# Attention scores of a recurrence by one fp32 product, routing work at step ends, and idle products on TensorE

## The diff under test

The scores are one fp32 product of `Tf` with an fp32 `vrep_ws` in place of three fp16 products, and ScalarE makes `Tf` first. The order of the small products changes so that each wait is for what comes first. VectorE's routing work is split in two: some stays ahead of the scans, the rest goes behind the step's last scan, in part one step earlier. TensorE gets two bursts of six products of 512 columns, one ahead of the last transposes of the attention and one behind them, and in steps without a unit three idle products of 448 columns in place of one of 384. The idle products now wait for `t1_ready`.

```diff
@@ -58,6 +58,8 @@
 EPS = 1e-5
 WS = 64.0
 WARM = 384
+ALONE = 448
+BURST = 512
 
 NODES = 64
 NODE_H = (np.log(22.0) - np.log(1e-8)) / (NODES - 1)
@@ -114,6 +116,7 @@
         w13 = sb("w13", [P, D])
         vcol = sb("vcol", [P, 1])
         vrep = sb("vrep", [P, P])
+        vrep_ws = sb("vrep_ws", [P, P])
 
         def parts(name, n):
             return [sb(f"{name}_{i}", [P, n], F16) for i in range(2)]
@@ -194,6 +197,7 @@
         u1 = sb("u1", [P, E])
         mask1 = sb("mask1", [P, E])
         negone = sb("negone", [P, 1])
+        ones16 = sb("ones16", [P, BURST], F16)
         el = sb("el", [P, E])
         es = sb("es", [P, 1])
         ers = sb("ers", [P, 1])
@@ -218,6 +222,7 @@
         ld_x = [sem(f"ld_x{g}") for g in range(4)]
         prep = sem("prep")
         b2_zero = sem("b2_zero")
+        ones_set = sem("ones_set")
         pads, init = sem("pads"), sem("init")
         xt_ps, xt_sb, xt_sb_act, fg_ps, f_sb, g_sb, hh_ps, hh_sb = (
             sem(n) for n in ("xt_ps", "xt_sb", "xt_sb_act", "fg_ps", "f_sb", "g_sb", "hh_ps", "hh_sb"))
@@ -231,6 +236,7 @@
         h1_done, h2_done = sem("h1_done"), sem("h2_done")
         split, f1_hi, f1_lo = sem("split"), sem("f1_hi"), sem("f1_lo")
         projected = sem("projected")
+        vws = sem("vws")
         t1_ready = sem("t1_ready")
         tf_ready = sem("tf_ready")
         t2_ready = sem("t2_ready")
@@ -331,6 +337,7 @@
             pool.dma_start(bvc[:, :], bv.rearrange("(p o) -> p o", o=1)).then_inc(ld_bias, 16)
             pool.dma_start(gam[:, :], gamma.partition_broadcast(DH)).then_inc(ld_bias, 16)
 
+            pool.memset(ones16[:, :], 1.0).then_inc(ones_set, 1)
             pool.memset(acc[1][:, :], 0.0).then_inc(stored, TS)
             for t in comb:
                 pool.memset(t[:, :], 0.0).then_inc(pads, 1)
@@ -455,8 +462,8 @@
                     normalise(i - 3)
 
             def tanh_of_item(p):
+                act.activation(Tf[p][:, :], psA[p][:, 0:W5], ACT.Tanh, scale=1 / WS).then_inc(tf_ready, 1)
                 act.activation(Tp[0][p][:, :], psA[p][:, 0:W5], ACT.Tanh, scale=1 / WS).then_inc(t1_ready, 1)
-                act.activation(Tf[p][:, :], psA[p][:, 0:W5], ACT.Tanh, scale=1 / WS).then_inc(tf_ready, 1)
 
 
             def gelu_of_unit(k, jp, jb, u):
@@ -503,7 +510,7 @@
 
                             act.wait_ge(stored, jb)
                         act.copy(acc[par][:, :], psT[:, 0:P]).then_inc(copied, TS)
-                    if early and i == 4:
+                    if early and i == 3:
                         act.wait_ge(xn_ps, jb + TS)
                         act.copy(xnT[0][par][:, :], psT[:, 0:P]).then_inc(xnT_done, TS)
                     if early and i == 8:
@@ -608,6 +615,13 @@
                     mm = pe.transpose(bank[7][:, u * P:(u + 1) * P], hn[b % 2][:, u, :], ident)
                 mm.then_inc(ht_ps, 1)
 
+            def idle_burst():
+
+                pe.wait_ge(pt_sb, B)
+                pe.wait_ge(ones_set, 1)
+                for _ in range(6):
+                    pe.matmul(bank[2][:, 0:BURST], ones16[:, 0:P], ones16[:, :], start=True, stop=True)
+
             project_fg(0)
             for i in range(B + 4):
                 if i < 3:
@@ -618,6 +632,8 @@
                     transpose_t1(i - 3)
                 if 0 <= i - 2 < B:
                     context(i - 2)
+                if i == B + 3:
+                    idle_burst()
                 if 0 <= i - 4 < B:
                     transpose_h(i - 4)
                 if i == 0:
@@ -628,15 +644,18 @@
                     project_out(i - 2)
 
 
+            idle_burst()
             pe.wait_ge(pads, 3)
             pe.wait_ge(h1_done, B)
             pe.wait_ge(h2_done, B)
             pe.wait_ge(exp_done, 2 * B)
             pe.wait_ge(split, SPLITS)
-
-
-            PRODUCTS = [(0, 0), (1, 0), (0, 1)]
+            pe.wait_ge(vws, 1)
+
+
+            PRODUCTS = [(0, 0), (0, 1), (1, 0)]
             ALL_PRODUCTS = PRODUCTS + [(1, 1)]
+            FIRST_PART, SECOND_PART = [(0, 0), (1, 0)], [(0, 1), (1, 1)]
 
             def product(out, weight, data, start, stop, which=PRODUCTS):
 
@@ -645,7 +664,7 @@
                                    stop=(stop and n == len(which) - 1))
                 return mm
 
-            w2w, w3w, w13w, vw, nvw = ([t[:, :] for t in w] for w in (w2p, w3p, w13p, vp, nvp))
+            w2w, w3w, w13w, nvw = ([t[:, :] for t in w] for w in (w2p, w3p, w13p, nvp))
 
             def h_parts(k, i, steps):
 
@@ -653,13 +672,13 @@
 
             product(psA[1][:, 0:W5], w2w, h_parts(0, 0, WIN), True, True).then_inc(projected, 1)
 
-            warm_in = hp[0][:, 0:WARM // B, :].rearrange("p t b -> p (t b)")
+            warm_in = hp[0][:, 0:ALONE // B, :].rearrange("p t b -> p (t b)")
 
             def early_work(i, par, jb):
                 if i == 0:
                     pe.wait_ge(t2_done, jb + TS)
                     pe.transpose(psT[:, 0:P], t2T[:, :, :].rearrange("p b t -> p (b t)"), ident).then_inc(tok_ps, TS)
-                if i == 3:
+                if i == 2:
                     pe.wait_ge(xn_done, jb + TS)
                     pe.transpose(psT[:, 0:P], xn[:, :], ident).then_inc(xn_ps, TS)
                 if i == 5:
@@ -688,39 +707,37 @@
 
                         relu = [bc(C16[p][:, :, 1]), bc(R2[p][:, :])]
                         pe.wait_ge(r1_ready, n)
-                        product(in5(psA[p][:, 0:W5]), w3w, relu, False, False, ALL_PRODUCTS[:2])
-
-                        if k == 0 and i == 1:
-
-                            pe.wait_ge(t2_ready, 1)
+                        product(in5(psA[p][:, 0:W5]), w3w, relu, False, False, FIRST_PART)
+
+                        pe.wait_ge(t2_ready, n)
                         product(psS[p][:, 0:W4], nvw, [Tp[j][1 - p][:, B:W5] for j in range(2)], True, False)
 
                         pe.wait_ge(r2_ready, n)
-                        product(in5(psA[p][:, 0:W5]), w3w, relu, False, True, ALL_PRODUCTS[2:]).then_inc(projected, 1)
+                        product(in5(psA[p][:, 0:W5]), w3w, relu, False, True, SECOND_PART).then_inc(projected, 1)
                     if chain:
 
                         if first:
 
-                            pe.wait_ge(tf_ready, 1)
+                            pe.wait_ge(t1_ready, 1)
                         product(psA[q][:, 0:W5], w2w, h_parts(k, i + 1, WIN), True, False)
                     if chain and not first:
 
-                        pe.wait_ge(g_ready, n)
                         pe.wait_ge(f_ready, n)
+                        if n == 1:
+                            pe.wait_ge(g_ready, 1)
                         pe.matmul(psS[p][:, 0:W4], fold_w, GF[1 - p][:, :], start=False, stop=False)
 
-                        tanh4 = [Tp[j][p][:, 0:W4] for j in range(2)]
-                        pe.wait_ge(t1_ready, n + 1)
-                        product(psS[p][:, 0:W4], vw, tanh4, False, False, PRODUCTS[:2])
+                        pe.wait_ge(tf_ready, n + 1)
+                        pe.matmul(psS[p][:, 0:W4], vrep_ws[:, :], Tf[p][:, 0:W4], start=False, stop=True).then_inc(score_ready, 1)
                     if chain:
                         product(in5(psA[q][:, 0:W5]), w13w, [bc(h) for h in h_parts(k, i, 1)],
                                 False, False)
+
                     if chain and not first:
-                        pe.wait_ge(t2_ready, n + 1)
-                        product(psS[p][:, 0:W4], vw, tanh4, False, True, PRODUCTS[2:]).then_inc(score_ready, 1)
-
-                    if chain and not first:
-                        pe.matmul(psA[p][:, 64:64 + WARM], w2w[0], warm_in, start=True, stop=True)
+                        pe.wait_ge(t1_ready, n + 1)
+                        for _ in range(1 if unit else 3):
+                            cols = WARM if unit else ALONE
+                            pe.matmul(psA[p][:, 64:64 + cols], w2w[0], warm_in[:, 0:cols], start=True, stop=True)
 
                     _, before, _ = (experts_step(k, base, i - 1, k > TILES) if i else
                                     experts_step(k - 1, base - TS, TS - 1, k - 1 > TILES))
@@ -770,6 +787,7 @@
                 dve.wait_ge(xt_ps, g + 1)
                 dve.tensor_copy(xT[:, 2 * g:2 * g + 2, :].rearrange("p b s -> p (b s)"), bank[g][:, :]).then_inc(xt_sb, 1)
             dve.wait_ge(ld_w, 16 * 4)
+            dve.tensor_scalar(vrep_ws[:, :], vcol[:, 0:1].to_broadcast([P, P]), WS, None, ALU.mult).then_inc(vws, 1)
             dve.tensor_copy(vrep[:, :], vcol[:, 0:1].to_broadcast([P, P])).then_inc(prep, 1)
             dve.tensor_tensor(w13[:, :], w1[:, :], w3[:, :], ALU.add).then_inc(prep, 1)
 
@@ -890,7 +908,6 @@
             dve.wait_ge(init, 9)
 
             dve.tensor_copy(GF[1][NODES:P, :], g_init[NODES:P, :]).then_inc(g_ready, 1)
-            dve.wait_ge(tf_ready, 1)
             dve.wait_ge(t1_ready, 1)
             dve.tensor_tensor(Tp[1][1][:, :], Tf[1][:, :], Tp[0][1][:, :], ALU.subtract).then_inc(t2_ready, 1)
```

(50 more changed lines are left out.)

## The computation

```python
def step(carry, ht):                       # 256 steps, batch 8, D = 128, window of 5
    H_prev, H_prev_tilde = carry
    temp = jnp.tanh(H_prev @ W1 + (ht @ W2)[:, None, :] + H_prev_tilde @ W3)
    w_t = jax.nn.softmax(temp @ v, axis=1)
    ht_hat = jnp.sum(H_prev_tilde * w_t, axis=1)
    ht_tilde = ht + jax.nn.relu(ht_hat)
    H_prev = jnp.concatenate([H_prev[:, 1:, :], ht[:, None, :]], axis=1)
    H_prev_tilde = jnp.concatenate([H_prev_tilde[:, 1:, :], ht_tilde[:, None, :]], axis=1)
    return ((H_prev, H_prev_tilde), ht_tilde)

x = conv_attention(x)                      # per image: softmax(f g^T) hh, projected, + x
t = to_tokens(x)
t = t + recurrence(layernorm(t))
t = t + experts(layernorm(t))              # router, softmax, top 2 of 8, gelu(x W1 + b1) W2 + b2
```

## The kernel as it stood

| What | Value |
| --- | --- |
| median of 3 runs | 588.93 us |
| the profiled execution's own time, its span | 588.87 us, 587.1 us |
| busy share of the span: PE, PEld, DVE, ACT, POOL | 93%, 72%, 72%, 70%, 14% |
| granted TensorE clock, 20 to 137 us | 0.50 |
| granted TensorE clock, 137 to 139, 139 to 141, 150 to 572 us | 0.50, 0.96, 1.00 |
| idle time of PE just before its starts at 82.73 and at 86.81 us | 3.35 us, 3.41 us |
| starts of the idle product (L723) at 133.20, 135.52, 137.85, 140.12 and 141.97 us | 2.32, 2.33, 2.27 and 1.85 us apart |

### Its profile

One profiled execution on the slowest core, in us unless ns is written; L12 is line 12 of the kernel. 1 busy time (PEld: TensorE's weight loads), 2 busy tenths in 40 slices (PEclk: granted clock), 3 DMA queues, 4 the chain that ended last, 5 costly groups with the idle time before them and its releaser, 6 DMA issues. The chain is left out here.

```text
span 587.1 us, 20781 instructions
## 1 busy us (share of the span) xinstructions
PE 547.3 (93%) x6720; PEld 423.6 (72%) x6720; DVE 424.4 (72%) x2790; ACT 408.3 (70%) x1935; POOL 83.1 (14%) x231
## 2 busy tenths in 40 slices
PE   6999748899999999999999999999999999999987
PEld 4455316668778778887887878777878787877775
DVE  3556557876777777777777777778777777777763
ACT  3335546667777777777777777777777777777764
POOL 1000000011111111111111111111111111111111
PEclk9555555557999999999999999999999999999999
DMA  8000000000000000000000000000000000000000
GB/s 233 9 2 1 0 1 2 2 2 3 2 8 3 7 3 7 3 8 2 8 3 7 3 7 2 7 3 6 3 6 3 8 2 7 3 6 3 6 3 11
DMA packets 7515, 5.93 MB, mean 10 GB/s; under 512 B 1216, under 2 KB 6896, under 8 KB 7408
## 3 DMA queue, kind: packets, MB, share of 16 engines
q1 hardware_dynamic: 6784, 4.57, 2.8%
q10 hardware_dynamic: 528, 0.03, 0.1%
q0 software_dynamic: 96, 0.00, 0.0%
HBM read 3.55 MB, written 1.05 MB: 8 GB/s over the span
## 5 line engine op out<-in xcount | busy, mean ns | idle before, releaser
L946 DVE TENSOR_TENSOR_SCAN CC<-th,DE 128x16 f32<-128x16 f32 x510 | 115.3, 226 | 0.8 <-issue 0.5
L748 PE MATMUL bank<-f,hid 128*128 128x128 f32 x512 | 113.9, 304 | 0.9 <-ACT hid L464 0.6
L644 PE MATMUL bank<-Tp,vp 128*128 128x32 f16 x765 | 103.3, 187 | 8.6 <-DVE Tp L984 0.2
L517 ACT ACTIVATE GF<-Z,cst 64x32 f32<-64x32 f32 x255 | 105.3, 413 | 7.4 <-ACT Z L498 0.4
L710 PE MATMUL bank<-GF,cst 128*128 128x32 f32 x510 | 102.8, 285 | 0.8 <-ACT GF L517 0.4
L493 ACT ACTIVATE th<-bank 128x32 f32<-128x32 f32 x255 | 51.1, 200 | 72.5 <-PE bank L644 72.5
L644 PE MATMUL bank<-xnT,f1p 128*128 128x128 f16 x1024 | 99.4, 220 | 0.6 <-ACT hid L464 0.6
L464 ACT ACTIVATE hid<-bank,b1T 128x128 f32<-128x128 f32 x256 | 94.8, 371 | 6.5 <-PE bank L644 5.7
L644 PEld LDWEIGHTS bank<-xnT,f1p 128*128 128x128 f16 x1024 | 78.2, 97 | 16.8 <-ACT hid L464 0.8
L710 PEld LDWEIGHTS bank<-GF,cst 128*128 128x128 f32 x510 | 81.2, 200 | 12.6 <-issue 1.0
L723 PE MATMUL bank<-hp,w2p 128*128 128x384 f16 x255 | 86.4, 339 | 0.0
(11 more groups left out here) (143 smaller groups left out, 915.7 us busy)
## 6 DMA issues: line engine op xcount, KB each, us to landing
x_tok<-in_x_dram SPq DMA_DIRECT2D x4, 256.0 KB, 4.8
f<-in_L_ffn_W_dram SPq DMA_DIRECT2D x1, 1024.0 KB
out_dram<-acc SPq DMA_DIRECT2D x16, 64.0 KB
w<-in_L_attn_W_dram SPq DMA_DIRECT2D x3, 64.0 KB, 3.7
cst<-shape_constants_dram SPq DMA_DIRECT2D x1, 148.5 KB, 2.4
wfg<-in_L_conv_Wf_dram ACTq DMA_DIRECT2D x1, 8.0 KB, 2.2
wfg<-in_L_conv_Wg_dram ACTq DMA_DIRECT2D x1, 8.0 KB, 2.3
bhc<-in_L_conv_bh_dram POOLq DMA_DIRECT2D x1, 0.1 KB, 3.1
```

The lines of the kernel that those rows point to most:

```text
L517: act.activation(GF[p][0:NODES, :], Z[p][:, :], ACT.Tanh, bias=half_nodes, scale=half_nodes).then_inc(f_ready, 1)
L644: mm = pe.matmul(out, weight[i], data[j], start=(start and n == 0), stop=(stop and n == len(which) - 1))
L748: mm = pe.matmul(psO[e % 2][:, 0:D], hid[u % 2][:, :], f2[:, u, :], start=(half == 0), stop=(half == HH - 1))
L946: return dve.tensor_tensor_scan(flat[0], flat[1], flat[2], 0.0, ALU.mult, ALU.add)
```

## On the chip

Change in run time: -4.8%.

The changed kernel takes 558.44 us, the median of 4 runs (556.65 to 564.46), against 587.05 us before; the ratio is 0.9519 with a 95% interval of 0.9437 to 0.9601. The forecast was 571 us with a range of 555 to 583: the time lies inside, but the gain is 28.6 us where 16 to 18 were forecast. Times are medians of all runs of a kernel, and a ratio leaves out runs that took over 1.5% more than that kernel's fastest one.

A forecast was written before the change was run, and what follows sets the result against it. The prediction took the 255-step recurrence, a ring through TensorE, ScalarE and VectorE, to bound the kernel. From 588.9 us it took 11 (scores), 1 (routing) and 5 (clock): 571.9, stated as 571, range 555 to 583 us.

The forecast's parts named there:

- the length of the ring: First tanh to scores' tanh: tanh 0.20, fp32 product 0.38, two hand-overs of about 0.05; 0.68 us, 0.14 less.
- the slack of TensorE: In steps with a unit, TensorE could take the next step's first weights only some 0.05 us earlier.
- My price for the new product: On TensorE's queue the fp32 score product takes about 0.2 us where the two fp16 products took 0.1.
- The scores' term in steps with a unit: The new scores gain about 0.05 us a step, not 0.14: 11 us over some 230 steps.
- the routing work: Routing moved to step ends gives perhaps 1 us, since the mean step is hardly above the plain one.
- The clock: Bursts bring the full clock from the first steps; some 22 steps without a unit and three with one gain about 5 us.
- my way to a slower kernel: Half clock lengthens 22 steps without a unit by 0.5 us each, fp32 product brings nothing: about 600 us; slower chance 0.06.

The follow-up runs named there:

- one other trace with the same bursts: The changed kernel with one more idle product of 256 columns in each step with a unit: 564.95 us.

## Looking back

### Why the prediction was right in direction and range, and too small in its gain

**The main cause.** The shorter way from the first tanh to the scores' tanh makes the gain. Each step is a ring of waits: TensorE's product with `R2`, ScalarE's first tanh, TensorE's score product, the scores' tanh, VectorE's scans and the next `R2`. With the new scores, the routing and the idle products as before, the recurrence lasted 458.6 us where the kernel before has 476.1, and the kernel took 564.9 us against 584.4 before. With everything but the scores, the new order of the small products included, it took 583.7, no better than the 584.8 before. In the trace of the changed kernel the scores' tanh starts 0.70 us after the first tanh, before 0.82. It now waits for one tanh and one fp32 product of `Tf` (0.41 us), and no longer for a second tanh, a subtraction on VectorE and a last fp16 product. Of these 0.12 us, 0.11 come back in every plain step with a unit (one that routing work doesn't hold up): 1.73 us for 1.84.

**Right: the length of the ring.** I had added a tanh of 0.20, a product of 0.38 and two hand-overs to 0.68 us, 0.14 less than before. Measured were 0.70 and 0.12: the product took 0.41.

**Wrong: the slack of TensorE.** The step that failed was that TensorE would give only 0.05 us of it back in steps with a unit, 11 us in all. I had taken its slack from one hand-over, from the start of the down product (the unit's fp32 product with `f2`) to the load of the next step's first weights. But those weights belong to the product with `C16`, and that product is not where the ring closes. Behind it TensorE waits for `R2`: before, the product with `R2` started 0.28 us after the one with `C16`, and with more work on TensorE the two came within 0.13. So some 0.15 us more lay there. The test was direct: 256 more idle columns, about 0.11 us of TensorE's time, in each step with a unit of the kernel before made the step 0.012 us longer and the time 1.0008 of what it was (0.995 to 1.0065). The changed kernel took the same load with 0.027 us a step, a quarter of it. My price for the new product was even too low: I had put 0.2 us on TensorE's queue in place of 0.1 for two fp16 products, and the trace has 0.25 (301.76 to 302.01) in place of 0.06 for the two and 0.04 for the third. The wait for `R2` took that up too: in the changed kernel the two products are 0.23 us apart, and the scores' tanh is followed by the product with `R2` after 0.77 us in both kernels. The scores' term in steps with a unit was therefore 0.091 us times 228, 20.7 us, where I had 11.

**Wrong in size: the routing work.** I had 1 us, from how little the mean step of the kernel before exceeds a plain one. That excess grows when the ring gets shorter: with the new scores and the old routing, the mean step was 1.772 us at a plain step of 1.73, and moving the routing brought it to 1.747, 228 times 0.024 = 5.6 us. One wait of it can be named: in step 3 of a tile TensorE's queue had a transpose of `xn` ahead, which waits for GpSimd, and the product with `R2` started 0.34 us after its input was there. The move also costs 1.7 to 2.1 us behind the recurrence: the tail, from the recurrence's end to the kernel's, was 21.8 us in the three kernels with the old routing and 23.5 to 23.9 in the five with the new one.

**The clock: put too high, and wrong in its means.** I had expected the bursts to bring the full clock from the first steps, and 5 us from it against the kernel before. In the trace of the changed kernel the first four steps ran at the half clock with three idle products, up to 2.41 us each where a step had taken 1.91, and the clock rose about 10 us after the recurrence began. The first 26 steps took 46.3 us for 49.1 before: 2.8 us, the new scores included. It was not the bursts: without them alone the time was 558.35 us against 558.44, and the clock rose in the third step. Without bursts and three idle products the recurrence was 5.2 us longer, but this is measured in a kernel with the new scores, which at the half clock are slower than the old ones. In my way to a slower kernel one sum is off: 1.12 less 0.32 less 0.20 us is 0.60 a step, where I had 0.5; the steps at the half clock took 2.41 for 1.91.

**Not foreseen: the new scores are slower at the half clock.** The step without a unit took 2.055 us with the new scores and one idle product, 1.935 before, and the first 26 steps 52.4 us for 49.1. At the half clock the scores' tanh starts 1.00 us after the first tanh with the new scores, before 0.87. So the early clock is worth more in the changed kernel than it would have been before: it pays for what the fp32 product costs at 1.2 GHz.

**The sum, by recurrences in the traces:** 476.1 before, 17.5 less by the scores (20.8 in the steps behind the 26th, 3.3 given back up to it, mostly at the half clock), 6.5 less by the routing, 5.2 less by the clock, 446.9 after; and 2.1 us more in the tail. Each part is counted with those before it in place. What stays open is how the routing's part stands in the time itself: the two kernels that differ by it alone took 564.9 and 564.5 us, and the spread of single runs is several microseconds.

### What to carry to other kernels

The slack of an engine in a ring is to be read at the hand-over where the ring closes, the last input that comes late, and not at the first instruction of the next round: an engine that starts a round late may make it up in a wait further on. Where the answer decides the sum, a known load added to that engine measures it. And when a ring gets shorter, work on the same queues that cost nothing before may begin to hold it up, so it is worth placing it again.

### What the runs showed of the hardware

- The same fp32 product with 32 columns lasts 0.61 us at the granted clock 0.50 (1.2 GHz) and 0.41 at 1.00 (2.4 GHz). The product behind it starts 0.43 us later at the one (91.25 to 91.68) and 0.25 at the other (301.76 to 302.01). At the half clock it also starts later, 0.35 us after the first tanh (90.90 to 91.25) and not 0.25 (301.51 to 301.76), with the fp32 product of `GF` just ahead of it. In the ring this turned a gain of 0.09 us a step into a loss of 0.12. Timeline of the kernel with the new scores alone, at the half clock, then the two tanhs of the kernel before:

```profile
90.90 0.20 ACT L465 ACTIVATE Tf<-bank 128x40 f32<-128x40 f32 x1 [0.15 <-PE bank L660]
...
91.25 0.61 PE L728 MATMUL bank<-Tf,vrep_ws 128*128 128x32 f32 x2
...
91.68 0.29 PE L660 MATMUL bank<-hp,w13p 128*128 128x40 f16 x3
...
91.90 0.20 ACT L500 ACTIVATE th<-bank 128x32 f32<-128x32 f32 x1 [0.70 <-PE bank L728]
```

```profile
111.21 0.20 ACT L458 ACTIVATE Tp<-bank 128x40 f16<-128x40 f32 x1 [0.15 <-PE bank L644]
...
112.08 0.20 ACT L493 ACTIVATE th<-bank 128x32 f32<-128x32 f32 x1 [0.56 <-PE bank L644]
```

- At the full clock the product behind an idle product of 384 columns starts 0.16 us after it, and the one behind 256 columns 0.11 us after it (300.93, 301.09 and 301.20 in the kernel before with 256 more columns; medians 0.162 and 0.108). The Trainium skill, page "TensorE: Matmul & The Clock Gate", section "Wait — 56ns, not 53.3ns?", gives the distance of matmuls back to back as the columns divided by 2.4 GHz plus about 2.5 ns; by it I estimate 0.163 and 0.109 us, and this trace agrees.
- In the changed kernel two bursts of six products of 512 columns, 2.77 us each and 1.26 us apart, with a pair of transposes in between, left the granted clock at 0.50; it rose at about 100 us, 10 us after the steps with three idle products began, and without the bursts at about 89 us, 6 us after. In one other trace with the same bursts the clock rose right behind them (0.93 over 84 to 88 us) and was at half again from 88 to 94 us.
- In the tail of the changed kernel the clock fell at about 544 us, after TensorE had waited 1.27 us for `xn`; before, it had waited 0.87 us with one unit more ahead of it, and the clock stayed at 1.00 up to the last microsecond of the span. All five kernels with the moved routing show this wait (1.27 or 1.28 us) and the fall; the three with the old routing waited 0.87 or 0.88 us and show no fall there. PE timeline, then windows of the changed kernel:

```profile
543.52 0.30 PE L683 MATMUL bank<-cst,xn 128*128 128x128 f32 x1 [1.27 <-POOL xn L366]
```

```profile
541.00:544.00 3.00, 1.35 (x14) 1.02 (x13) 0.89 (x4) 0.88 (x4) 1.55 (x3) 0.99 0.00 0
544.00:547.00 3.00, 3.00 (x23) 2.82 (x23) 0.92 (x4) 1.19 (x5) 0.00 (x0) 0.50 0.00 0
547.00:550.00 3.00, 2.96 (x30) 2.52 (x29) 1.17 (x7) 2.01 (x7) 1.24 (x6) 0.94 0.01 3
```

By these windows the clock was at half for some 3.4 us. The transpose of `xn` starts 4.7 to 4.8 us behind the last `Z` in all eight kernels, so the longer tail comes behind it. From the trace I estimate its parts: one unit more stands behind the wait (0.56 us), and three units at the half clock took 0.91 to 0.96 us in place of 0.56, 1.15 us more. That is 1.7 of the 2.1 us. Neither part was tried by itself.
